# A dense feed-forward stage: seven-step quantization, residuals added out of PSUM, another order on ACT

## The chip, the cores and the metric

The program runs on one core of one Trainium2 chip, as one launch. The metric is the device time of one execution in microseconds. The engines named below are PE (TensorE), DVE (VectorE), ACT (ScalarE), POOL (GpSimd) and SP (SyncE, which only issues transfers here). Each engine works through its own queue in order; engines wait for one another by semaphores.

## What is computed

Two transformer layers of 4096 rows of 256 numbers, each sublayer followed by a residual and a layer norm. The edit lies in layer 0: the output projection and norm of its attention, and its feed-forward part with blockwise 4-bit quantization of activations and weights.

```python
def fp4_quant_dequant(x):                       # blocks of 16 along the last dim
    xb = x.reshape(shape[:-1] + (shape[-1] // BLOCK, BLOCK))
    scale = jnp.max(jnp.abs(xb), axis=-1, keepdims=True) / 6.0
    scale = jnp.maximum(scale, jnp.float32(1e-12))
    xn = xb / scale
    idx = jnp.searchsorted(_MID, jnp.abs(xn))
    q = _GRID[idx] * jnp.sign(xn) * scale       # grid 0, .5, 1, 1.5, 2, 3, 4, 6
...
gate = fp4_linear(x, w_gate)                    # 256 -> 704
y = fp4_linear(x, w_up)                         # 256 -> 704
h = jax.nn.silu(gate) * y
return fp4_linear(h, w_down)                    # 704 -> 256
...
x = _layernorm(x + _L0_attn_ref(...), axis=-1)
x = _layernorm(x + _L0_ffn_ref(...), axis=-1)
```

## The kernel before

The program has five stages in a row: a prologue, the attention of layer 0, the dense stage (`stage_dense`, the one that is edited), linear attention with the router, and the experts. The order of the work is written out by hand: each engine has a block of code that is its queue, and a fixed order of waits in it. Nothing plans or moves it.

The dense stage works on 32 tiles of 128 rows, four tiles to a chunk (`TPC` = 4), eight chunks. A first tile of a chunk is t = 0 in the code, a fourth tile t = 3. For a tile i:

- Eight tiles ahead (`FAR`), PE transposes the attention's heads into `ps_da` (`turn_heads`, L1313), ACT copies them to `d_aT` (`heads`, L1427), and PE makes the out product into `ps_dy` (`out_rows`): first an identity matmul of the residual `x` (L1320), then the product with `wo` (L1323). ACT copies the sum to `d_z` (`kept`, L1434), DVE takes its statistics (`stats_z`, L1555). `ps_dy` is one buffer.
- Once a chunk, in a first tile, DVE gathers the four means (`gather_z`, L1566), ACT takes the roots (`root_z`, L1439, with a table load), DVE inverts (`invert_z`, L1576), and ACT normalizes four tiles into `x1` (`norm_z`, L1449). The same exists for the second norm, two chunks behind (`gather_d`, `root_d`, `invert_d`, `norm_d`).
- DVE quantizes the chunk's rows in nine steps of 1024 columns, four in the second tile and five in the third (`quantize_rows`, `QSTEPS`); in the fourth tile PE transposes the result, half into `ps_da` and half into `ps_dd` (`turn_rows`, L1334), and ACT copies it to `d_xs` (`rows`, L1464).
- PE makes the up projection into `ps_du` (`up`, L1344), ACT takes SiLU of the gate half (`silu`, L1470), DVE multiplies into `d_h` (L1619) and quantizes it in nine steps of 704 columns (`quantize_hidden`, L1186 to L1202). Between step 1 and step 2 stand the statistics of other tiles. PE transposes the result (`turn_hidden`, L1354), ACT copies it to `d_hT` (`hidden`, L1478).
- PE makes the down product into `ps_dd` (`down`): an identity matmul of `x1` (L1360), then the product (L1364). ACT copies the sum to `d_zd` (`summed`, L1487), and DVE takes its statistics (`stats_d`, L1560).

In the first three tiles of a chunk PE does heads, up projection of the next tile, hidden transposes, out product, down product; in the fourth the up projection comes after rows and out product, since it needs the next chunk's rows. The steps of a quantization are numbered from 0, as in the code. POOL adds a bias to each loaded chunk of `x` (`add_bias`, L1232), when SP's transfer of it has landed. Weights are quantized with the same nine steps inside the attention stage.

Of the kernel before, what the change touches and what calls it, by code (L numbers as in the profile page):

```python
# [49 lines left out]
    "d_": "load0 load1 w xb atr aev y zc zbn zag zroot zneg znorm qa qtr xsev up silu h q tr trev down zd "  # L50
# [976 lines left out]
QUANT_STEPS = 9  # L1027
HALF = WROWS * D // 2
# [145 lines left out]
QSTEPS = ((0, 0), (0, 4), (4, 9), (9, 9))  # L1174


def quantize_step(dve, done, base, k, x, out, scale, inv, v, m):
# [19 lines left out]
    elif k == 6:  # L1197
        dve.scalar_tensor_tensor(v, v, NUDGE, m, ALU.mult, ALU.add).then_inc(done, 1)
    elif k == 7:
        dve.tensor_tensor(m, v, m, ALU.subtract).then_inc(done, 1)  # L1200
    else:
        dve.tensor_tensor(blocks(out), blocks(m), wide(scale), ALU.mult).then_inc(done, 1)  # L1202
# [43 lines left out]
def stage_dense(nc, g, a, lc):  # L1246

    with ExitStack() as ctx:
# [24 lines left out]
        QS = QUANT_STEPS  # L1273

        gu = [(kc, r0, min(4, WROWS - r0)) for kc in range(KC) for r0 in range(0, WROWS, 4)]

# [8 lines left out]
        with nc.Block() as block:  # L1285
            @block.sync
            def _(sp):
                for c in range(2, CHUNKS):
                    sp.wait_ge(s["y"], up_to((c - 1) * TPC))
                    load_chunk(sp, g, a, held, c)  # L1290
# [14 lines left out]
            def _(pe):  # L1305
# [10 lines left out]
                def out_rows(k):  # L1316
                    c, t = divmod(k, TPC)
                    pe.wait_ge(s["zc"], up_to(k))
                    pe.wait_ge(s["xb"], up_to(c + 1))
                    pe.matmul(ps_y[:, 0:D], ident[:], x[:, c % 2, t, :], start=True, stop=False)  # L1320
                    pe.wait_ge(s["aev"], up_to(k + 1))
                    for kc in range(KC):
                        mm = pe.matmul(ps_y[:, 0:D], aT[:, k % 2, kc, :], wo[:, kc, :], start=False, stop=(kc == KC - 1))  # L1323
# [33 lines left out]
                def down(i, turned):  # L1357
                    pe.wait_ge(s["zd"], up_to(i))
                    pe.wait_ge(s["xsev"], up_to(2 * turned))
                    pe.matmul(ps_d[:, 0:D], ident[:], x1[:, i, :], start=True, stop=False)  # L1360
                    for f in range(FT):
                        if f % (FT // 2) == 0:
                            pe.wait_ge(s["trev"], up_to(2 * i + f // (FT // 2) + 1))
                        mm = pe.matmul(ps_d[:, 0:D], hT[0:rows_of(f), i % 2, f, :], wdn[0:rows_of(f), f, :],  # L1364
                                       start=False, stop=(f == FT - 1))
                    mm.then_inc(s["down"], 1)

                def turn_up(n):
                    kc, r0, many = gu[n]
                    pe.wait_ge(sw["q"], up_to(2 * QS))  # L1370
# [21 lines left out]
                for f in range(FT):  # L1392
                    pe.wait_ge(sw["q"], up_to(3 * QS))
# [28 lines left out]
            def _(act):  # L1422
# [6 lines left out]
                def kept(k):  # L1429
                    c, t = divmod(k, TPC)  # L1430
                    act.wait_ge(s["y"], up_to(k + 1))
                    if c >= 2:
                        act.wait_ge(s["znorm"], up_to((c - 1) * TPC))
                    act.activation(z[:, c % 2, t, :], ps_y[:, 0:D], ACT.Copy).then_inc(s["zc"], 1)  # L1434

# [29 lines left out]

                def silu(i):
# [15 lines left out]
                def summed(i):  # L1482
                    c, t = divmod(i, TPC)
                    act.wait_ge(s["down"], up_to(i + 1))
                    if c >= 2:
                        act.wait_ge(s["dnorm"], up_to((c - 1) * TPC))
                    act.activation(zd[:, c % 2, t, :], ps_d[:, 0:D], ACT.Copy).then_inc(s["zd"], 1)  # L1487

                act.wait_ge(s["eps"], up_to(1))
                heads(0)  # L1490
                for k in range(TPC):
                    if k + 1 < TPC:
                        heads(k + 1)
                    kept(k)
                root_z(0)
                norm_z(0)
                heads(TPC)
                for k in range(TPC, 2 * TPC):
                    if k + 1 < 2 * TPC:
                        heads(k + 1)  # L1500
                    kept(k)
# [6 lines left out]
                for i in range(NT):  # L1508
                    c, t = divmod(i, TPC)
                    if t == 0:  # L1510
                        if c + 1 < CHUNKS:
                            root_z(c + 1)
                        if c >= 2:
                            root_d(c - 2)
                        if c + 1 < CHUNKS:
                            norm_z(c + 1)
                    if i + FAR < NT:
                        heads(i + FAR)
                    if t == TPC - 1 and c + 1 < CHUNKS:
# [3 lines left out]
                    if t == TPC - 1 and i + FAR < NT:  # L1523
                        kept(i + FAR)
# [1306 lines left out]
```

## Time and profile before

| | |
|---|---|
| median of three runs | 3313.53 us (3309.25 to 3314.63) |
| span of the profiled execution | 3309.0 us |
| the profiled execution's own time | not recorded beside its span |
| dense stage, from its first transposes to its last norm | about 411 us |
| its eight chunks | chunk 0 from 1821.6 us, chunks 1 to 5 from 1864.7, 6 from 2103.5, 7 from 2151.9, end 2197.4 |

Time inside the span is counted from its first instruction. A window's row gives the busy time of each engine in that stretch; an engine that is busy for nearly all of it may set its length, and one that isn't was waiting for something. PE's times are modelled, as matmuls overlap. A row of the timeline gives the start and the length of one instruction or of a few alike, and, in brackets, how long the engine was idle before it and what ended that.

### The profile page before, as it was taken

How to read it: one execution, taken by the hardware profiler on the slowest of the kernel's cores; microseconds unless marked ns; L12 is line 12 of the kernel's file. 1: busy time of each engine (PE TensorE's matmuls, PEld its weight loads, DVE VectorE, ACT ScalarE, POOL GpSimd, SP SyncE). 2: the span in 40 equal slices, each digit the busy share in tenths (PEclk: the TensorE clock that was granted, in tenths of full speed). 3: DMA queues.
4: the chain of work that ended last, by engine and by line, in shares of the span. 5: the costliest groups of instructions: out<-in, count | busy, mean ns of one | idle time of the engine just before them, and what ended most of it. 6: DMA issues, size and time to landing. Idle time of an engine off the chain costs nothing. (4 is left out here: it accounts for less than half of the span.)

```text
span 3309.0 us, 66579 instructions
## 1 busy us (share of the span) xinstructions
PE 3030.8 (92%) x23204; PEld 1717.3 (52%) x23205; DVE 2421.6 (73%) x6512; ACT 1804.5 (55%) x2265; POOL 1437.6 (43%) x737
## 2 busy tenths in 40 slices
PE   4679999999999999999977999889999968999997
PEld 2233333333333333333323555556776747999996
DVE  5689999999999999999974888855665553333334
ACT  5236888888888888888875343332332323111112
POOL 3337787878787878787863000000011131111110
PEclk8788999999999999999998999989999979999999
DMA  5874443322344333224521011030000015555555
GB/s 138 196 217 98 96 91 83 83 71 57 93 95 95 85 87 76 76 61 94 99 66 30 13 26 30 0 102 1 14 18 20 21 47 194 181 184 178 186 176 204
DMA packets 201716, 304.68 MB, mean 92 GB/s; under 512 B 86208, under 2 KB 150560, under 8 KB 199264
## 3 DMA queue, kind: packets, MB, share of 16 engines
q1 hardware_dynamic: 192224, 277.73, 32.0%
q0 software_dynamic: 7632, 22.16, 1.9%
q8 instruction: 161, 2.64, 0.3%
q10 hardware_dynamic: 1584, 1.21, 0.1%
q14 instruction: 115, 0.94, 0.1%
HBM read 238.91 MB, written 62.13 MB: 91 GB/s over the span
## 5 line engine op out<-in xcount | busy, mean ns | idle before, releaser
L904 DVE CUSTOM_DVE_ANT_0 ps_r<-ps_r,toep 128x512 f32<-128x512 f32 x1894 | 1252.7, 716 | 70.2 <-PE ps_r L833 30.7
L1009 ACT ACTIVATE prob<-ps_s,csc 128x1024 f32<-128x1024 f32 x768 | 831.5, 1118 | 165.7 <-PE ps_s L857 143.7
L963 POOL TENSOR_TENSOR tb<-tb,toep 128x1024 f32<-128x1024 f32 x240 | 568.6, 2369 | 264.1 <-ACT tb L999 235.6
L833 PE MATMUL ps_r<-w 96*128 96x512 bf16 x1894 | 647.1, 383 | 8.0 <-DVE mp L904 4.1
L966 POOL TENSOR_TENSOR tb<-tb,mb 128x1024 f32<-128x1024 f32 x256 | 613.6, 2397 | 62.4 <-DVE tb L917 43.6
L873 PE MATMUL ps_o<-prob,vp 128*32 128x256 f32 x8192 | 550.4, 386 | 1.2 <-ACT prob L1006 0.9
L833 PEld LDWEIGHTS ps_r<-w 96*128 96x128 bf16 x1894 | 181.6, 97 | 403.3 <-DVE mp L904 256.4
L873 PEld LDWEIGHTS ps_o<-prob,vp 128*32 128x32 f32 x8192 | 214.2, 109 | 271.9 <-issue 179.2
L1773 POOL DMA_INDIRECT slots_scratch<-l_xh,l_place x64 | 63.3, 989 | 649.8 <-PE ps_lr L1799 415.6
L857 PE MATMUL ps_s<-p 120*128 120x512 bf16 (+1 forms) x1024 | 305.3, 382 | 27.8 <-DVE tb L917 15.4
L857 PE MATMUL ps_s<-w 120*128 120x512 bf16 (+1 forms) x1024 | 306.6, 381 | 10.2 <-ACT tb L999 9.2
L2583 ACT ACTIVATE e_aT<-e_u 128x1024 f32<-128x1024 f32 x71 | 75.0, 1057 | 421.2 <-DVE e_u L2652 421.2
L1006 ACT ACTIVATE prob<-tb 128x1024 f32<-128x1024 f32 x256 | 272.0, 1063 | 2.4 <-POOL tb L966 2.4
L2620 POOL DMA_INDIRECT ytok_scratch<-e_y,e_name x71 | 69.4, 978 | 463.7 <-DVE e_y L2698 463.7
L2527 PEld LDWEIGHTS ps_eu<-e_hT,moe_w 128*128 128x128 f32 x2272 | 266.0, 193 | 7.8 <-DVE e_hT L2643 4.3
L2527 PE MATMUL ps_eu<-e_hT,moe_w 128*128 128x128 f32 x2272 | 266.7, 276 | 3.6 <-DVE e_hT L2643 3.6
L904 DVE DVE_READ_ACCUMULATOR2_ANT mp<- 128x1 f32 x1894 | 266.1, 140 | 0.0
L999 ACT ACTIVATE tb<-ps_s 128x1024 f32<-128x1024 f32 x240 | 247.1, 1030 | 31.6 <-PE ps_s L857 30.3
L2545 PE MATMUL ps_ed<-w,e_aT 128*128 x1136 | 257.0, 379 | 0.8 <-DVE e_y L2698 0.8
L2652 DVE TENSOR_TENSOR e_u<-ps_eu,moe_cols 128x1024 f32<-128x1024 f32 x71 | 87.0, 1225 | 210.0 <-PE ps_eu L2527 210.0
L2545 PEld LDWEIGHTS ps_ed<-w,e_aT 128*128 128x128 f32 x1136 | 210.3, 190 | 26.9 <-issue 1.2
L2238 DVE TENSOR_TENSOR l_sm<-ps_ls,l_tri 128x256 f32<-128x256 f32 x256 | 95.4, 417 | 105.8 <-PE ps_ls L1884 53.0
(331 smaller groups left out, 3736.3 us busy)
## 6 DMA issues: line engine op xcount, KB each, us to landing
moe_w<-in_W_dram SPq DMA_DIRECT2D x71, 1024.0 KB
w<-scr_scratch SPq DMA_DIRECT2D x176, 192.0 KB
mb<-mrow_scratch SPq DMA_DIRECT2D x16, 2048.0 KB, 7.6
scr_scratch<-part SPq DMA_DIRECT2D x64, 384.0 KB, 7.2
p<-scr_scratch SPq DMA_DIRECT2D x112, 192.0 KB
w<-scr_scratch SPq DMA_DIRECT2D x80, 128.0 KB
moe_pt<-slots_scratch SPq DMA_DIRECT2D x72, 132.0 KB, 2.1
vscr_scratch<-vsb SPq DMA_DIRECT2D x8, 1024.0 KB, 10.5
```

Source lines behind the costliest of these rows:

```text
L833: pe.matmul(ps_r[:, bank, :], buf[:, hh, 0, qt * P:(qt + 1) * P], buf[:, hh, 1, kc * CH:(kc + 1) * CH], start=True, stop=True)\
L857: mm = pe.matmul(ps_s[:, n % 2, hh, :], buf[0:rows, hh, KEY, kb * P:(kb + 1) * P], buf[0:rows, hh, var, qb * CH:(qb + 1) * CH], start=True ...
L873: mm = pe.matmul(out.rearrange("p (j c) -> p j c", c=P), vp[whose.par][:, kb, hh, :], prob[:, m % RING, hh, :].rearrange("p (j f c) -> p f ...
L904: dve.tensor_tensor_reduce(ps_r[:, bank, :], ps_r[:, bank, :], toep[:, col:col + CH], 1.0, -3.0e38, ALU.mult, ALU.max, mp[:, whose.par, hh ...
L963: pool.tensor_tensor(tb[:, k % DIAGS], tb[:, k % DIAGS], toep[:, col:col + CH].unsqueeze(1) .broadcast_to([P, 2, CH]), ALU.mult).then_inc( ...
L966: pool.tensor_tensor(tb[:, k % DIAGS], tb[:, k % DIAGS], mb[:, this.par, :, qb * CH:(qb + 1) * CH], ALU.add).then_inc(s["less"], 1)
L999: act.activation(tb[:, k % DIAGS], ps_s[:, (mine - 1) % 2], ACT.Copy).then_inc(s["copied"], 1)
L1006: act.activation(prob[:, n % RING], tb[:, k % DIAGS], ACT.Exp).then_inc(s["exp"], 1)
L1009: act.activation(prob[:, n % RING], ps_s[:, mine % 2], ACT.Exp, scale=csc[:, qb * TB + kb:qb * TB + kb + 1]).then_inc(s["exp"], 1)
L2238: dve.tensor_tensor(sm[:, k % 2, i:i + HG // 2], ps_s[:, k % 2, i:i + HG // 2], tri[:].unsqueeze(1).broadcast_to([P, HG // 2, P]), ALU.mul ...
L2527: mm = pe.matmul(ps_u[:, tile.par, f, :], w1[:, tile.par, kc, f * P:(f + 1) * P], hT[:, kc, :], start=(kc == 0), stop=(kc == KC - 1), skip ...
L2545: mm = pe.matmul(ps_d[:, 0:D], aT[:, this.par, f, :], w["w2"][:, bass.ds(e, 1), f, :].rearrange("p a n -> p (a n)"), start=(f == 0), stop= ...
```

## The change

Activations are quantized in seven steps on DVE instead of nine (`quantize_short`): the scaled values are multiplied by the nudge in step 3, ACT writes the magnitudes times 2^22 into `m` (`size_rows`, `size_hidden`), and two combined steps take the maximum with a floor and subtract. The weights keep nine steps. The statistics that stood behind step 1 stand behind step 3. Both residuals are no longer matmuls: DVE adds them while it empties PSUM, in `stats_z` and `stats_d`, and the copies `kept` and `summed` on ACT go. On ACT the copy of the heads comes first in each tile, then the magnitudes, then the roots; `norm_z` moves to the end of a chunk's first tile and `norm_d` to the end of the second tile. SP's load of a chunk waits for a residual addition where it waited for an out product. In the stage's start, the rows of chunk 0 and their magnitude stand ahead of the heads of chunk 1 on ACT.

```diff
-QSTEPS = ((0, 0), (0, 4), (4, 9), (9, 9))
+QSTEPS = ((0, 0), (0, 4), (4, 7), (7, 7))
...
+def quantize_short(dve, done, sized, base, sizes, k, x, out, scale, inv, v, m):
...
+    elif k == 3:
+        dve.scalar_tensor_tensor(blocks(v), blocks(x), NUDGE, wide(inv), ALU.mult, ALU.mult).then_inc(done, 1)
+    elif k == 4:
+        dve.wait_ge(sized, up_to(sizes))
+        dve.scalar_tensor_tensor(v, m, FLOOR, v, ALU.max, ALU.subtract).then_inc(done, 1)
+    elif k == 5:
+        dve.scalar_tensor_tensor(m, m, FLOOR, v, ALU.max, ALU.subtract).then_inc(done, 1)
     else:
         dve.tensor_tensor(blocks(out), blocks(m), wide(scale), ALU.mult).then_inc(done, 1)
...
                 for c in range(2, CHUNKS):
-                    sp.wait_ge(s["y"], up_to((c - 1) * TPC))
+                    sp.wait_ge(s["zc"], up_to(2 * (c - 1) * TPC - 1))
                     load_chunk(sp, g, a, held, c)
...
                 def out_rows(k):
-                    c, t = divmod(k, TPC)
-                    pe.wait_ge(s["zc"], up_to(k))
-                    pe.wait_ge(s["xb"], up_to(c + 1))
-                    pe.matmul(ps_y[:, 0:D], ident[:], x[:, c % 2, t, :], start=True, stop=False)
+                    pe.wait_ge(s["zc"], up_to(max(0, 2 * k - 1)))
                     pe.wait_ge(s["aev"], up_to(k + 1))
...
                     pe.wait_ge(s["xsev"], up_to(2 * turned))
-                    pe.matmul(ps_d[:, 0:D], ident[:], x1[:, i, :], start=True, stop=False)
...
+                def size_hidden(i):
+                    act.wait_ge(s["q"], up_to(QS * i + 4))
+                    act.activation(mf[:], vf[:], ACT.Abs, scale=HALVES).then_inc(s["size"], 1)
...
                 root_z(0)
                 norm_z(0)
-                heads(TPC)
+                size_rows(0)
                 for k in range(TPC, 2 * TPC):
-                    if k + 1 < 2 * TPC:
-                        heads(k + 1)
-                    kept(k)
+                    heads(k)
...
                     if i + FAR < NT:
                         heads(i + FAR)
+                    size_hidden(i)
+                    if t == 2 and c + 1 < CHUNKS:
+                        size_rows(c + 1)
+                    if t == 0 and c + 1 < CHUNKS:
+                        root_z(c + 1)
+                    if t == 0 and c >= 2:
+                        root_d(c - 2)
...
                 def stats_z(k):
                     c, t = divmod(k, TPC)
-                    dve.wait_ge(s["zc"], up_to(k + 1))
-                    dve.bn_stats(stz[:, t, :], z[:, c % 2, t, :]).then_inc(s["zbn"], 1)
+                    dve.wait_ge(s["y"], up_to(k + 1))
...
+                    dve.tensor_tensor(z[:, c % 2, t, :], ps_y[:, 0:D], x[:, c % 2, t, :], ALU.add).then_inc(s["zc"], 1)
+                    dve.wait_ge(s["zc"], up_to(2 * k + 1))
+                    dve.bn_stats(stz[:, t, :], z[:, c % 2, t, :]).then_inc(s["zc"], 1)
...
                 def stats_d(i):
                     c, t = divmod(i, TPC)
+                    dve.wait_ge(s["down"], up_to(i + 1))
...
+                    dve.tensor_tensor(zd[:, c % 2, t, :], ps_d[:, 0:D], x1[:, i, :], ALU.add).then_inc(s["zd"], 1)
...
-                        if k == 1:
+                        if k == 3:
                             if i >= 2:
                                 stats_d(i - 2)
                             if i and i - 1 + FAR < NT:
                                 stats_z(i - 1 + FAR)
```

ACT's queue in a first tile, in the kernel before (L1439 `root_z`, L1444 `root_d`, L1449 `norm_z`, L1427 `heads`, L1470 `silu`, L1478 `hidden`, L1434 `kept`, L1455 `norm_d`):

```order
L1439 ACT_TABLE_LOAD
L1439 ACTIVATE d_rz<-d_mvz,d_eps 128x4
L1444 ACTIVATE d_rd<-d_mvd,d_eps 128x4
L1449 ACTIVATE x<-d_z,d_nz,d_rz 128x256 x4
L1427 ACTIVATE d_aT<-ps_da 128x256
L1470 ACT_TABLE_LOAD
L1470 ACTIVATE d_sg<-ps_du 128x704
```

And in the changed kernel, where L1460 is `heads`, L1498 `size_hidden`, L1465 and L1470 the roots, L1504 `silu`, L1512 `hidden` and L1475 `norm_z`:

```order
L1460 ACTIVATE d_aT<-ps_da 128x256
L1498 ACTIVATE d_mf<-d_vf 128x704
L1465 ACT_TABLE_LOAD
L1465 ACTIVATE d_rz<-d_mvz,d_eps 128x4
L1470 ACTIVATE d_rd<-d_mvd,d_eps 128x4
L1504 ACT_TABLE_LOAD
L1504 ACTIVATE d_sg<-ps_du 128x704
L1512 ACTIVATE d_hT<-ps_dt 128x384
L1512 ACTIVATE d_hT<-ps_dt 128x256
L1512 ACTIVATE d_hT<-ps_dt 64x128
L1475 ACTIVATE x<-d_z,d_nz,d_rz 128x256 x4
```

The heads stand ahead of the roots, a magnitude stands between them, and the four norms stand at the tile's end. Each has two table loads.

DVE's queue in a fourth tile, in the kernel before (L1619 makes `d_h`, L1560 and L1555 are the two statistics, the rest are the nine steps):

```order
L1619 TENSOR_TENSOR d_h<-d_sg,ps_du 128x704
L1186 TENSOR_REDUCE d_fsc<-d_h 128x44
L1188 TENSOR_SCALAR d_fsc<-d_fsc 128x44
L1560 BN_STATS d_std<-d_zd 128x6
L1555 BN_STATS d_stz<-d_z 128x6
L1190 RECIPROCAL d_fsc<-d_fsc 128x44
L1192 TENSOR_TENSOR d_vf<-d_h,d_fsc 128x704
L1194 TENSOR_SCALAR d_mf<-d_vf 128x704
L1196 TENSOR_SCALAR d_mf<-d_mf 128x704
L1198 SCALAR_TENSOR_TENSOR d_vf<-d_vf,d_mf 128x704
L1200 TENSOR_TENSOR d_mf<-d_vf,d_mf 128x704
L1202 TENSOR_TENSOR d_hq<-d_mf,d_fsc 128x704
```

And in the changed kernel (L1585 and L1576 are the additions out of PSUM):

```order
L1646 TENSOR_TENSOR d_h<-d_sg,ps_du 128x704
L1217 TENSOR_REDUCE d_fsc<-d_h 128x44
L1219 TENSOR_SCALAR d_fsc<-d_fsc 128x44
L1221 RECIPROCAL d_fsc<-d_fsc 128x44
L1223 SCALAR_TENSOR_TENSOR d_vf<-d_h,d_fsc 128x704
L1585 TENSOR_TENSOR d_zd<-ps_dd,x 128x256
L1587 BN_STATS d_std<-d_zd 128x6
L1576 TENSOR_TENSOR d_z<-ps_dy,w 128x256
L1578 BN_STATS d_stz<-d_z 128x6
L1226 SCALAR_TENSOR_TENSOR d_vf<-d_mf,d_vf 128x704
L1228 SCALAR_TENSOR_TENSOR d_mf<-d_mf,d_vf 128x704
L1230 TENSOR_TENSOR d_hq<-d_mf,d_fsc 128x704
```

Two steps on 704 columns are gone, and two additions of 256 columns stand with their statistics two steps later.

PE's queue in the same tile of the changed kernel, with the semaphores it waits for (L1368 `turn_rows`, L1357 `out_rows`, L1378 `up`):

```order
L1368 MATMUL ps_da<-ident,d_xq 128x128 [waits d_aev,d_qa]
L1368 MATMUL ps_da<-ident,d_xq 128x128 x3
L1368 MATMUL ps_dd<-ident,d_xq 128x128 [waits d_zd]
L1368 MATMUL ps_dd<-ident,d_xq 128x128 x3
L1357 MATMUL ps_dy<-w,d_aT 128x256 [waits d_aev,d_zc]
L1357 MATMUL ps_dy<-w,d_aT 128x256
L1378 MATMUL ps_du<-wgu,d_xs 128x512 [waits d_xsev,d_h]
```

The order is that of the kernel before without the identity matmul; `d_zd` and `d_zc`, which ACT's copies raised before, are raised by the two DVE additions.

## Rows read from the trace of the kernel before

**Rows 1.** The page's first line.

```profile
span 3309.0 us, 66579 instructions
```

**Rows 2.** Windows by chunk: stretch, length, busy us (count) by engine, clock, DMA, GB/s.

```profile
1786.00:1821.60 35.60, 28.60 (x120) 20.59 (x120) 19.21 (x29) 14.55 (x32) 5.41 (x2) 0.86 0.29 60
1821.60:1864.70 43.10, 39.13 (x137) 24.09 (x138) 37.70 (x60) 15.08 (x33) 0.00 (x0) 0.92 0.11 22
1864.70:2103.50 238.80, 218.69 (x842) 141.56 (x841) 204.70 (x339) 91.79 (x205) 14.62 (x17) 0.97 0.09 20
2103.50:2151.90 48.40, 40.48 (x138) 23.75 (x137) 38.41 (x67) 15.94 (x34) 0.00 (x0) 0.93 0.00 1
2151.90:2197.40 45.50, 38.22 (x147) 23.42 (x145) 31.67 (x64) 19.32 (x42) 0.00 (x0) 0.98 0.00 1
```

**Rows 3.** Waits in 1821 to 2193: total us, times, longest.

```profile
PE ps_dy L1323 <- ACT d_aT L1427: 15.2, 6, 4.0
...
PE ps_da L1334 <- DVE d_xq L1202: 7.3, 7, 1.8
```

**Rows 4.** Timeline of PE, first tile of chunk 3: start, length, instruction, idle before.

```profile
1970.59 2.08 PE L1323 MATMUL ps_dy<-w,d_aT 128*128 128x256 f32 x4 [2.93 <-ACT d_aT L1427]
```

**Rows 5.** Timeline of PE, fourth tile of chunk 2.

```profile
1952.08 0.60 PE L1320 MATMUL ps_dy<-w,ident 128*128 128x256 f32 x2
1952.51 1.03 PE L1323 MATMUL ps_dy<-w,d_aT 128*128 128x256 f32 x4
1953.38 4.89 PE L1344 MATMUL ps_du<-wgu,d_xs 128*128 128x512 f32 x12
```

**Rows 6.** Timeline of DVE, the same fourth tile.

```profile
1951.01 0.88 DVE L1619 TENSOR_TENSOR d_h<-d_sg,ps_du 128x704 f32<-128x704 f32 x1
...
1952.94 0.42 DVE L1560 BATCH_NORM_STATS2 d_std<-d_zd 128x6 f32<-128x256 f32 x1
...
1954.98 0.53 DVE L1194 TENSOR_SCALAR d_mf<-d_vf 128x704 int32<-128x704 int32 x1
...
1956.10 0.89 DVE L1198 SCALAR_TENSOR_TENSOR d_vf<-d_vf,d_mf 128x704 f32<-128x704 f32 x1
...
1959.09 0.89 DVE L1619 TENSOR_TENSOR d_h<-d_sg,ps_du 128x704 f32<-128x704 f32 x1 [0.18 <-ACT d_sg L1470]
```

**Rows 7.** Groups by line and shape: count, then busy us, mean ns, idle before.

```profile
L1006 ACT ACTIVATE prob<-tb 128x1024 f32<-128x1024 f32 x256 | 272.0, 1063 | 2.4 <-POOL tb L966 2.4
L2238 DVE TENSOR_TENSOR l_sm<-ps_ls,l_tri 128x256 f32<-128x256 f32 x256 | 95.4, 417 | 105.8 <-PE ps_ls L1884 53.0 <-PE ps_lo L1910 51.2
...
L1470 ACT ACTIVATE d_sg<-ps_du 128x704 f32<-128x704 f32 x32 | 24.2, 757 | 107.4 <-PE ps_du L1344 107.3
```

**Rows 8.** Timeline of DVE, rows of chunk 3 quantized in chunk 2's second and third tiles.

```profile
1934.80 1.21 DVE L1186 TENSOR_REDUCE d_asc<-x 128x64 f32<-128x1024 f32 x1
...
1938.01 0.88 DVE L1619 TENSOR_TENSOR d_h<-d_sg,ps_du 128x704 f32<-128x704 f32 x1
...
1945.83 0.69 DVE L1194 TENSOR_SCALAR d_ma<-d_va 128x1024 int32<-128x1024 int32 x1
...
1947.28 1.22 DVE L1198 SCALAR_TENSOR_TENSOR d_va<-d_va,d_ma 128x1024 f32<-128x1024 f32 x1
```

**Rows 9.** Timeline of DVE, first tile of chunk 3.

```profile
1963.95 0.38 DVE L1566 BATCH_NORM_AGGREGATE d_mvz<-d_stz 128x2 f32<-128x6 f32 x4
```

**Rows 10.** Timeline of the stage's start, DVE, POOL and PE.

```profile
1804.24 1.23 DVE L1192 TENSOR_TENSOR d_va<-x,d_asc 128x1024 f32<-128x1024 f32 x1
1804.62 3.06 POOL L1232 TENSOR_TENSOR w<-w 128x1024 f32<-128x1024 f32 x1 [18.89 <-DMA w<-in_x_dram]
...
1811.51 0.60 PE L1396 MATMUL ps_dt<-ident,w 128*128 128x128 f32 x4
...
1815.85 4.96 PE L1344 MATMUL ps_du<-wgu,d_xs 128*128 128x512 f32 x12 [0.83 <-ACT d_xs L1464]
```

**Rows 11.** Timeline of DVE, first tile of chunk 3, beside the bias addition.

```profile
1960.93 2.32 DVE L1188 TENSOR_SCALAR d_fsc<-d_fsc 128x44 f32<-128x44 f32 x1
```

More of the change, by code:

```diff
@@ L1200, in quantize_step @@
         dve.tensor_tensor(m, v, m, ALU.subtract).then_inc(done, 1)
+    else:
+        dve.tensor_tensor(blocks(out), blocks(m), wide(scale), ALU.mult).then_inc(done, 1)
+def quantize_short(dve, done, sized, base, sizes, k, x, out, scale, inv, v, m):
+    p, n = x.shape[0], x.shape[1]
+    blocks = lambda t: t.rearrange("p (b k) -> p b k", k=BLK)
+    wide = lambda t: t.unsqueeze(2).broadcast_to([p, n // BLK, BLK])
+    if k:
+        dve.wait_ge(done, up_to(base + k))
+    if k == 0:
+        dve.tensor_reduce(scale, blocks(x), AX.X, ALU.max, apply_absolute_value=True).then_inc(done, 1)
+    elif k == 1:
+        dve.tensor_scalar(scale, scale, 1.0 / 6.0, 1e-12, ALU.mult, ALU.max).then_inc(done, 1)
+    elif k == 2:
+        dve.reciprocal(inv, scale).then_inc(done, 1)
+    elif k == 3:
[5 more added lines that the diff above has]
+        dve.scalar_tensor_tensor(m, m, FLOOR, v, ALU.max, ALU.subtract).then_inc(done, 1)
     else:
@@ L1272, in stage_dense, with sizes_to_hidden, sizes_to_rows @@
         FAR = 2 * TPC
-        QS = QUANT_STEPS
+        QS = SHORT_STEPS
+        WQ = QUANT_STEPS
         gu = [(kc, r0, min(4, WROWS - r0)) for kc in range(KC) for r0 in range(0, WROWS, 4)]
+        def sizes_to_hidden(i):
+            return i + 2 + min(CHUNKS - 1, len(range(2, i, TPC)))
+        def sizes_to_rows(c):
+            return TPC * (c - 1) + 3 + c + 1 if c else 1
         def up_bank(n):
@@ L1480, in hidden @@
                         ins.then_inc(s["trev"], 1)
[L1482 to L1487, printed above, removed]
                 act.wait_ge(s["eps"], up_to(1))
-                heads(0)
                 for k in range(TPC):
-                    if k + 1 < TPC:
-                        heads(k + 1)
-                    kept(k)
+                    heads(k)
                 root_z(0)
                 norm_z(0)
-                heads(TPC)
+                size_rows(0)
                 for k in range(TPC, 2 * TPC):
-                    if k + 1 < 2 * TPC:
-                        heads(k + 1)
-                    kept(k)
+                    heads(k)
                 act.wait_ge(sw["ev"], up_to(len(gu)))
@@ L1633, in _ @@
                                 gather_d(CHUNKS - 2)
-                        if k == 6 and t == 0:
+                        if k == 5 and t == 0:
                             if c + 1 < CHUNKS:
@@ L1638, in _ @@
                                 invert_d(c - 2)
[L1639 removed]
+                        if k == 5 and i == NT - 1:
                             invert_d(CHUNKS - 2)
```

53 lines of the change are left out of this document (23 added, 30 removed).

## Prediction

> **What bounds the kernel now.** The page's first line gives a span of 3309.0 us [rows 1]; the time of the profiled execution outside its span is not recorded. The three runs go from 3309.25 to 3314.63, median 3313.53: the span is 0.14% under the median. I make the sum in microseconds of this trace and take it off the median. A measurement of this kernel can tell about 0.2% (6.6 us) from no change.
>
> I read the windows by chunk first [rows 2]. The edited stage is 411 us, an eighth of the span: a start of 35.6 us, chunk 0 with 43.1, chunks 1 to 5 with 238.8 (47.8 each), chunk 6 with 48.4, and chunk 7 with the end, 45.5. In chunks 1 to 5 PE is busy 218.7 us and DVE 204.7: two nearly full engines that take turns waiting. The waits [rows 3] say where. PE waits for the transposed heads (d_aT) 15.2 us in 6 times, each in the first tile of a chunk, because ACT does root and norms before it copies the heads; and for the quantized rows (d_xq) 7.3 us in 7 times, in the fourth tile. The first is dearer than its length. After 2.93 us of idle the four products of the rows took 2.08 us [rows 4], against 1.03 in the fourth tile [rows 5]: half speed, so the granted clock had fallen to the lower of its two levels, 1.2 GHz for 2.4. The windows' mean clock is 0.92 to 0.97 in the chunks [rows 2].
>
> **The change, part by part: DVE.** A fourth tile holds only the tile's own work: 8.08 us from one d_h to the next, 0.18 of it waiting, so 7.90. From step 4 to the first step that stays are 1.12 us [rows 6]: the two steps that go. Two additions out of PSUM come; the nearest row is a 128x256 addition out of PSUM, 417 ns [rows 7], with some 0.05 us until its dependent statistics start: 0.94 for two. New tile: 7.90 - 1.12 + 0.94 = 7.72 us. The rows' quantization is 3.21 us in the second tile and 5.18 in the third; the latter loses 1.45 and becomes 3.73 [rows 6, 8]. The first tile has gathers and inversions besides; four means took 0.38 us [rows 9], three more such groups make it 1.1 (estimate). DVE for three tiles: 3 x 7.72 + 1.1 + 3.21 + 3.73 = 31.2 us.
>
> **PE.** Two identity products go from each tile; one takes 0.43 us, from 1952.08 to 1952.51 [rows 5]. That is 3.4 us per chunk, and ACT no longer copies the sums. With the heads ahead of the roots, the first-tile stall goes too. PE's busy time per chunk, 218.7 / 5 = 43.7, stretches at half speed included, becomes 40.3 [rows 2]. Laid end to end, PE reaches the rows' transposes in the fourth tile about 0.8 us before DVE delivers the rows (estimate), so DVE sets the 31.2.
>
> **ACT.** The magnitudes are not in the old trace. The nearest rows are SiLU on 128x704, 757 ns, and 128x1024 out of SBUF, 1063 ns [rows 7]. I take 0.76 and 1.06. Cover on DVE: between step 3 and step 4 stand two additions and two statistics, about 1.6 us; magnitude and two handoffs of 0.05 need 0.86. So nothing is exposed while ACT comes to it at once; without cover it costs 0.86 per tile. DVE waits there with everything else of its tile queued behind it, and PE waits for that.
>
> **The new wait.** In the fourth tile PE does the rows' transposes; their second half overwrites ps_dd, and the next out product overwrites ps_dy. Before, ACT had emptied both long ago. Now they are emptied by DVE additions that stand behind step 3 of this very tile. After d_h, step 4 began 3.97 us later; without the two statistics, which overlap other steps (0.42 each by row, 0.55 together), step 3 ends at 3.42 [rows 6]. First addition done at 3.85, second at 4.65; then the out product, 0.87 us, then from the up projection's start to the next d_h 5.71 us, 1953.38 to 1959.09 [rows 5, 6]; with 0.2 for handoffs 11.4. Chunk: 31.2 + 11.4 = 42.6. PE idles some 3 us meanwhile, where it waited 1.0 on average. That is as long as the idle that took the clock down, so I expect half speed behind it: the out product pays 1.05 again [rows 4, 5], the start of the up projection a little: 1.2 us. **Chunk 43.8**, from 42.6 (clock holds) to 46.2 (half speed for half of the up projection, 2.4 more, half of its 4.89 us [rows 5]).
>
> **The start.** The four rows of chunk 1 now need DVE to empty ps_dy, but DVE first finishes the rows of chunk 0, and ACT does that magnitude before it copies the heads. Without identity products the start reaches the norms about 1.5 us earlier (half of 4 x 0.86 at half speed; DVE limits the rest). Step 3 began at 1804.24 and took 1.23 [rows 10], so it now ends at 1804.0; magnitude to 1805.1, three steps of 3.73 to 1808.9. Then the first addition, and three pairs of product and addition in turn at 1.55 (1.03 + 0.42 + handoffs): the last product ends at 1813.5, where the next job began at 1811.51 [rows 10]. So 2 us later, and more at half speed after the longer idle: I take 3, bounds 1 to 6. The up projection at 1815.85 [rows 10] moves by as much.
>
> SP loads a chunk after an addition now, and not after a product; it has about four tiles of lead before the heads are needed, so nothing. Norms later: the rows need them at the end of the second tile, some 5 us after they are done; nothing, and the heads wait for them if that cover is gone.
>
> **The sum** (gain against the trace): chunks 1 to 5, 238.8 - 5 x 43.8 = 19.8. Chunk 0 has no statistics of the down product in two tiles and fewer of the rows: about 41.9, gain 1.2 (-1 to 2.4). Chunk 6 has no heads: 31.2 - 1.6, and a fourth tile without the out product but with the row copies on its path, 10.8 and 1.4 for the clock: 41.8, gain 6.6 (4 to 8). Chunk 7 and the end: the down product waits there for ACT behind the up projection anyway, so dropping the identity is worth nothing; the last tile saves the two steps and one ACT handoff, and the last hidden rows come earlier: 2.5 (1 to 4, estimates from 1.12 and the handoffs). Start: -3.0. Together 27.1: **3286 us.**
>
> **Rivals.** A: the forecast. B: the clock holds through the 3 us. For it: idles of 1.0 in the fourth tile left the out product at 1.03 [rows 3, 5]; against it: 2.93 did not [rows 4]. Then 42.6 per chunk: 25.8 + 2.4 + 7.9 + 2.5 - 3.0 = 35.6, 3278 us. C: half speed holds through half of the up projection: 46.2 per chunk, 7.8 - 1.2 + 4.2 + 2.5 - 3.0 = 10.3, 3303 us.
>
> D: GpSimd's bias addition and DVE get in each other's way. In the first tile of a chunk a small DVE step lasted 2.32 us beside it [rows 11]; but a DVE step with two SBUF tensors kept its 1.23 us beside it, and GpSimd took 3.06 [rows 10]. The addition falls later now, into the second tile, where no DVE step of the first kind stands, so I count nothing. If the additions and combined steps there were held as long, four chunks would pay 2.35 each on DVE's path: 9.4 us, 3296 us. (The Trainium skill, GPSIMD Engine Reference, section 8, Key points, says that GpSimd contends with DVE instructions that have two SBUF inputs as well as with the two-port modes, which speaks against this change, since its new steps have two. By that rule D happens; by row 1804.24 it is GpSimd that pays.)
>
> E, on the other side: the magnitudes come late. ACT's queue is in order, and the heads stand ahead of the magnitude; they wait for PE's transposes, which stand behind the previous down product. Spare is 1.6 - 0.86 = 0.75 us, and in the second tile the heads end just when step 3 does. Where they come over 0.75 us late in every tile, each exposes up to 0.86, 32 x 0.86 = 27.5, and the rows 8 x 1.1 = 8.8: 36 us back, 3322 us. Against it: a DVE that slips lets PE catch up, so it limits itself. That a magnitude costs a table load is excluded by the program: each chunk holds two, as before.
>
> F: C, with 8 us more in the chunks where the additions wait for the down product as the statistics did for the sums: 3309 us, no change.
>
> **How the numbers follow.** A 0.50, B 0.14, C 0.13, D 0.07, E 0.08, F 0.08. Faster 0.84 (A to D), same 0.08, slower 0.08. The range is to hold A to D with the bounds of start and end: B less 6 is 3272, C is 3303; outside lie E and F, 0.16.
>
> **What would show it.** Chunks of 43 to 45 us. d_h to d_h of 7.7 to 8 us in a tile without rows. No wait of ps_dy for d_aT in first tiles; in fourth tiles a PE wait of about 3 us for d_zd and d_z, with the next products at half speed. d_vf's step 4 without a wait for ACT; if it waits, E. DVE steps of over 2 us beside GpSimd would be D. In the start, three out products each waiting for d_z. I am wrong if the chunk stays above 47 us, or if first tiles wait elsewhere for as long.

## The result, and the profile after

The changed kernel takes 3295.66 us (median of 4 runs, 3293.24 to 3297.76) against 3313.57 (4 runs, 3309.25 to 3314.63): ratio 0.9951, 95% interval 0.9938 to 0.9965. It is faster by 17.9 us where 27 was forecast, inside the range. The traces agree: the span is 3291.5 against 3309.0 us [rows 1].

The work ahead of the stage ends up to 7 us earlier or later from one profiled execution to the next. So below "the stage" is the time inside one trace from the first transposition of heads to the first product of the next stage that is no transposition: 414.55 us before, 397.41 after. It is one execution of each kernel, so a difference of a few us between two stages counts only where the timed ratios show it too. Windows of the kernel after, one for each of [rows 2] (start, chunk 0, chunks 1 to 5, chunk 6, chunk 7 with the end; same columns):

```profile
1786.00:1827.70 41.70, 28.63 (x104) 19.51 (x103) 20.15 (x35) 12.97 (x26) 4.96 (x2) 0.68 0.24 51
1827.70:1869.60 41.90, 36.61 (x125) 22.12 (x126) 34.36 (x55) 16.75 (x31) 0.33 (x1) 0.92 0.00 0
1869.60:2093.80 224.20, 206.85 (x762) 127.08 (x761) 188.85 (x330) 96.54 (x190) 15.99 (x17) 0.95 0.11 26
2093.80:2137.30 43.50, 37.99 (x129) 21.99 (x129) 35.02 (x61) 18.40 (x35) 0.00 (x0) 0.92 0.00 1
2137.30:2180.10 42.80, 35.43 (x135) 21.57 (x133) 30.03 (x62) 20.28 (x40) 0.00 (x0) 0.98 0.00 1
```

Against [rows 2] the start is 6.1 us longer at a clock of 0.68 (0.86 before), chunk 0 is 1.2 shorter, chunks 1 to 5 14.6, chunk 6 4.9 and the end 2.7. By tiles, chunks 1 to 5 gain 22.6 us in the first tiles, 8.6 in the second and 8.3 in the third, and lose 24.9 in the fourth. Waits of TensorE from 1786 to 2183 us, with the start, the answer to [rows 3]:

```profile
PE ps_dd L1368 <- DVE d_zd L1585: 19.4, 7, 3.0
PE ps_da L1350 <- ACT d_aT L1460: 8.4, 2, 7.9
```

The first tiles' wait for the head (15.2 us) is gone; the fourth tiles wait for the sums instead, 19.4 us in 7 times. The 7.9 us lie in the start, whose rows stand against those of [rows 10] (timeline of PE):

```profile
1805.03 0.69 PE L1350 MATMUL ps_da<-ident,w 128*128 128x128 f32 x2 [7.93 <-ACT d_aT L1460]
...
1809.88 2.08 PE L1357 MATMUL ps_dy<-w,d_aT 128*128 128x256 f32 x4 [2.03 <-DVE d_z L1576]
...
1815.07 2.08 PE L1357 MATMUL ps_dy<-w,d_aT 128*128 128x256 f32 x4 [0.52 <-DVE d_z L1576]
...
1821.94 4.96 PE L1378 MATMUL ps_du<-wgu,d_xs 128*128 128x512 f32 x12 [0.83 <-ACT d_xs L1490]
```

The out products wait for d_z and run at half speed, and the first up product starts at 1821.94 (1815.85 before). Timeline of PE in chunk 2's fourth tile, the answer to [rows 5]:

```profile
1945.28 0.66 PE L1368 MATMUL ps_da<-ident,d_xq 128*128 128x128 f32 x4 [0.19 <-DVE d_xq L1230]
1948.94 0.72 PE L1368 MATMUL ps_dd<-ident,d_xq 128*128 128x128 f32 x4 [3.00 <-DVE d_zd L1585]
1949.72 2.08 PE L1357 MATMUL ps_dy<-w,d_aT 128*128 128x256 f32 x4
1951.59 5.50 PE L1378 MATMUL ps_du<-wgu,d_xs 128*128 128x512 f32 x12
```

Behind 3.00 us of idle the out product took 2.08 us, the half-speed figure of [rows 4], and the up product 5.50 instead of 4.89. DVE waits for this: its next d_h, the first of chunk 3, comes after 5.08 us of idle. Rows of DVE and of GpSimd (POOL) from the start and from chunk 3's first two tiles:

```profile
1804.81 2.10 DVE L1226 SCALAR_TENSOR_TENSOR d_va<-d_ma,d_va 128x1024 f32<-128x1024 f32 x1 [1.19 <-ACT d_ma L1494]
...
1957.91 0.89 DVE L1646 TENSOR_TENSOR d_h<-d_sg,ps_du 128x704 f32<-128x704 f32 x1 [5.08 <-ACT d_sg L1504]
...
1969.30 2.92 DVE L1223 SCALAR_TENSOR_TENSOR d_vf<-d_h,d_fsc 128x704 f32<-128x704 f32 x1
```

```profile
1802.88 2.94 POOL L1260 TENSOR_TENSOR w<-w 128x1024 f32<-128x1024 f32 x1 [17.29 <-DMA w<-in_x_dram]
...
1969.12 2.35 POOL L1260 TENSOR_TENSOR w<-w 128x1024 f32<-128x1024 f32 x1 [41.12 <-DMA w<-in_x_dram]
```

The step at 1969.30 takes 0.89 us elsewhere and 2.92 here; it began 0.18 us after GpSimd's bias addition and ended 0.75 after it. In the start the step at 1804.81 takes 2.10 us, 1.22 elsewhere. In the three other chunks with an addition a step of 0.87 us takes 1.47 or 1.48. This is case D, which was to show itself by "DVE steps of over 2 us beside GpSimd".

### The profile page after: what moved, and what is told of

Same layout as the page of the kernel before. It is cut to its first block and busy times, and to the rows that moved or that the text cites. A ratio compares the mean times of both kernels' runs of the same rounds, so it can differ in the third digit from the quotient of the medians.

```text
span 3291.5 us, 66289 instructions
## 1 busy us (share of the span) xinstructions
PE 3012.1 (92%) x23076; PEld 1698.2 (52%) x23077; DVE 2398.5 (73%) x6496; ACT 1811.8 (55%) x2241; POOL 1438.2 (44%) x737
## 5 line engine op out<-in xcount | busy, mean ns | idle before, releaser
L966 POOL TENSOR_TENSOR tb<-tb,mb 128x1024 f32<-128x1024 f32 x256 | 613.3, 2396 | 62.3 <-DVE tb L917 43.5
L1378 PE MATMUL ps_du<-wgu,d_xs 128*128 128x512 f32 (+1 forms) x384 | 166.7, 586 | 6.4 <-DVE d_h L1646 4.8
```

Of the source, the lines that this page charges most:

```text
L966: pool.tensor_tensor(tb[:, k % DIAGS], tb[:, k % DIAGS], mb[:, this.par, :, qb * CH:(qb + 1) * CH], ALU.add).then_inc(s["less"], 1)
L1378: mm = pe.matmul(ps_u[:, lo:hi], xs[:, c % 2, kc, t * P:(t + 1) * P], wgu[:, kc, lo:hi], start=(kc == 0), stop=(kc == KC - 1), skip_group_ ...
```

## The experiments

All times are device microseconds; ratios are against the kernel before, run on the same chip. The kernel before took 3309.51 us beside e1 to e4, 3308.75 beside e6 to e9 and 3308.30 beside e10 to e12, so the ratios compare the runs and the medians do not. "Start" goes to the first d_h, "chunks 1-5" from the fifth d_h to the 25th.

| run | median | ratio | stage | start | chunks 1-5 |
|---|---|---|---|---|---|
| before | 3313.57 | | 414.55 | 35.67 | 238.81 |
| after | 3295.66 | 0.9951 | 397.41 | 41.94 | 224.14 |
| e1 sums early in fourth tile | 3279.43 | 0.9905 | 377.47 | 41.94 | 204.60 |
| e2 start reordered | 3288.97 | 0.9934 | 393.69 | 37.31 | 225.26 |
| e3 no bias addition | 3281.68 | 0.9916 | 386.55 | 38.62 | 216.09 |
| e4 TensorE kept busy | 3281.89 | 0.9911 | 386.32 | 41.67 | 216.84 |
| e6 order alone on before | 3282.64 | 0.9920 | 386.14 | 35.67 | 218.04 |
| e8 late bias | 3283.24 | 0.9922 | 384.13 | 38.71 | 217.62 |
| e9 head behind roots | 3293.71 | 0.9949 | 393.04 | 41.63 | 219.23 |
| e10 norms early | 3318.60 | 1.0029 | 423.85 | 41.62 | 243.29 |
| e11 made to meet | 3294.23 | 0.9955 | 396.98 | 38.66 | 225.60 |
| e12 e6 with late bias | 3279.24 | 0.9908 | 383.14 | 35.45 | 216.44 |
| e7 e1, e2 and late bias | 3251.69 | 0.9824 | 357.38 | 34.12 | 200.53 |

**Is it GpSimd? (e3, e8, e11)** e3 leaves the addition out:

```diff
-    pool.tensor_tensor(d["x"][:, c % 2], d["x"][:, c % 2], d["bo"]...., ALU.add)
-        .then_inc(s["xb"], 1)
+    pool.sem_inc(s["xb"], 1)
```

> Against the kernel after, the addition of the output bias to the rows by GpSimd (one instruction of 2.4 to 3.1 us for each of chunks 2 to 7) is left out; the result is computed without that bias in these chunks. My theory: a DVE instruction with two inputs in the chip's SBUF that starts while the addition runs is held until it ends (0.89 us became 2.92 us at 1969.30 in the trace of the kernel after, 0.87 became 1.47 and 1.48 three times more), and the tile in which that happens is 0.6 to 2.0 us longer; in chunks 1 to 5 these sum to 4.2 us, in all 4 to 5 us: the time is 3290.5 to 3292 us. Rival: the holds are in slack and the second tiles are long for another reason: 3295 to 3296 us.

It gave 10.9 us in the stage, twice the theory: 3.3 in the start, 4.2 in the second tiles, which is what the theory had summed, and 3.4 in the fourth tiles, where the clock fell less. (The edit leaves the bias out in all eight chunks; the first two additions lie ahead of the stage, where nothing moved: from the start of the last attention products to the first transposition it is 6.76 us with the edit, 6.72 without.) My sum had counted the held steps alone. That the 3.4 us are the meetings' is not shown: the fourth tiles of e3 and of e8, below, differ by 2.5 us without a held step in either. e8 keeps the addition and moves it to where DVE idles:

```diff
                 for c in range(2, CHUNKS):
+                    if c == 2:
+                        pool.wait_ge(s["qa"], up_to(QS))
+                    else:
+                        pool.wait_ge(s["q"], up_to(QS * TPC * (c - 2)))
                     add_bias(pool, g, held, c)
```

> The kernel after with all of its work; only the start of GpSimd's bias addition is moved: from the arrival of the rows (second tile of a chunk) to the end of the fourth tile's quantization, where DVE waits 5 us for the next up product, and for the first of them behind the quantization of the first rows. Theory, from the run without the addition (dense stage, from its first transposition to the first product of the stage behind it, 386.55 us, where the kernel after takes 397.41; start 38.6 against 41.9, chunks 1 to 5 216.1 against 224.1): it is the meeting with DVE's instructions that costs, not the addition, so the stage takes 386 to 388 us and the time is 3282 to 3286 us. Rival: half of the gain or more was that the addition's own transfers or its wait by DVE were gone: 392 us or more in the stage, 3289 us or more.

384.13 us: all of it comes back without leaving out work, and 2.4 us more than in e3, which lie in the fourth tiles. e11 makes the two meet on purpose, in the third tile (the edit against e8):

```diff
-                        pool.wait_ge(s["q"], up_to(QS * TPC * (c - 2)))
+                        pool.wait_ge(s["q"], up_to(QS * (TPC * (c - 3) + 2) + 2))
```

> The run with the late bias addition (stage 384.13 us), with GpSimd's start moved on purpose to the third tile of a chunk, at the end of DVE's second quantization step, so that DVE's fourth step (two SBUF inputs, 0.89 us) begins some 0.4 us after the addition. Theory: that step is held until the addition ends, so it lasts 2.5 to 2.9 us, the third tile of five chunks grows by 1.5 to 2.0 us, and the stage by 7 to 10 us plus what the clock does: 391 to 396 us. Rival: the two share the access, each slower, as in the rows of the kernel before (1.23 us beside 3.06): the step takes under 1.3 us and the stage stays within 2 us, 384 to 386 us.

Timelines of DVE and of POOL, third tile of chunk 2:

```profile
1935.89 0.43 DVE L1221 RECIPROCAL d_fsc<-d_fsc 128x44 f32<-128x44 f32 x1
1936.35 2.68 DVE L1223 SCALAR_TENSOR_TENSOR d_vf<-d_h,d_fsc 128x704 f32<-128x704 f32 x1
1938.96 0.41 DVE L1589 TENSOR_TENSOR d_zd<-ps_dd,x 128x256 f32<-128x256 f32 x1
```

```profile
1935.94 2.35 POOL L1260 TENSOR_TENSOR w<-w 128x1024 f32<-128x1024 f32 x1 [42.87 <-DVE d_fsc L1219]
```

The step lasts 2.68 us for 0.89, the third tile 13.13 for 11.35, and the stage is 12.9 us longer than e8's, just over the theory's 391 to 396: five times 1.8 in the third tiles, the other 3.8 in the fourth tiles. Held steps are shown as the cause of the longer tiles. The clock's part goes with them (granted clock 0.75 to 0.87 in all five fourth tiles behind a held step, in e8 0.87 in four of seven and 1.00 in three), but how the one leads to the other was not traced.

**What does the clock cost? (e4)** Products that nobody reads fill TensorE's wait:

```diff
+                def keep_warm(i):
+                    pe.wait_ge(s["h"], up_to(i + 1))
+                    for _ in range(6):
+                        pe.matmul(ps_u[:, 0:D], ident[:], wgu[:, 0, 0:D], ...)
...
+                            if c:
+                                keep_warm(TPC * c - 1)
                             pe.wait_ge(s["zd"], up_to(sums))
```

> Against the kernel after, six products of 256 columns whose result nobody reads are put into TensorE's queue in the fourth tile of each chunk from the second on, between the two halves of the transposition, where TensorE waits 3.0 us for the sums (L1368). My theory: the wait stays, but the granted clock does not fall behind it, so that the out product takes 1.03 us instead of 2.08 and the up product of the fourth tile 4.9 instead of 5.5 to 6.5 us: 1.7 to 2.5 us for each of 7 chunks, 12 to 17 us in all where nothing else ends later, so 3279 to 3285 us. Rival 1: the clock is not what ends the fourth tile (DVE's quantization is), so the out and up products are shorter and the time is the same: 3295 us. Rival 2: the filling itself ends later than the sums and delays them: 0.5 to 1 us for each chunk, 3299 to 3303 us.

Timeline of PE, fourth tile of chunk 3 (L1363 is the filling):

```profile
1993.95 2.86 PE L1363 MATMUL ps_du<-wgu,ident 128*128 128x256 f32 x12
1996.81 0.66 PE L1375 MATMUL ps_dd<-ident,d_xq 128*128 128x128 f32 x4
1997.60 1.13 PE L1357 MATMUL ps_dy<-w,d_aT 128*128 128x256 f32 x4
1998.57 4.89 PE L1385 MATMUL ps_du<-wgu,d_xs 128*128 128x512 f32 x12
```

The out product takes 1.13 us, the up product 4.89, and the fourth tile 11.27 in six chunks and 11.14 in the seventh, where the kernel after has 12.3 to 13.7; the granted clock in these tiles is 1.00 for 0.75 to 0.87. The clock is worth 12.4 us in the fourth tiles; the stage is 11.1 shorter, as one second tile has a longer held step there (12.98 us for 11.43). The clock does not fall each time: without held steps (e8) three fourth tiles of seven show 11.1 to 11.3 us and four 12.8 to 13.0.

**Does the wait itself cost? (e1, e2)** In e1 DVE takes the sums of the fourth tile ahead of its d_h, and ACT the rows ahead of the magnitudes (DVE's part of the edit):

```diff
+                    if t == TPC - 1:
+                        stats_d(i - 2)
+                        if i - 1 + FAR < NT:
+                            stats_z(i - 1 + FAR)
                     dve.wait_ge(s["silu"], up_to(i + 1))
```

> Against the kernel after, one thing is moved: in the fourth tile of each chunk DVE adds the down residual and the next out residual ahead of its quantization steps, not behind step 3, and ACT copies the rows of the next chunk ahead of the magnitudes. My theory: TensorE's wait for the sums at L1368 (7 times, 3.0 us each in the trace of the kernel after) goes, and with it the half-speed stretch behind it (out product 2.08 us, up product 5.47 to 6.47 us where 4.89 is full speed: 1.7 to 2.5 us for each chunk). That is 4.7 to 5.5 us for each of 7 chunks where TensorE can take it all; a chunk then takes about 39 to 40 us instead of 43.9 to 46.8, and the time is 3262 to 3275 us (20 to 33 us under the kernel after). Rival: DVE has all of its work on the path in the fourth tile, and the sums taken ahead only push the quantization behind; then the wait moves from L1368 to the down product of the fourth tile, the chunk stays at 43 to 44 us, and the time is 3290 to 3300 us.

The stage loses 19.9 us and the timed median 15 by the ratios, both under the theory's 20 to 33. TensorE's waits for the sums are gone. The fourth tile falls from 12.8 us (chunks 1 and 2) to 7.2; the third pays 1.6 of that, as the two sums now lie in it, and the last chunk's third 4.4, since there the sum waits 5.4 us for a down product that is late. In e2, ACT evacuates the second chunk's heads ahead of norms and magnitudes, and DVE adds its sums ahead of and between the rows' steps (DVE's part of the edit):

```diff
+                stats_z(TPC)
                 for k in range(QS):
                     quantize_rows(0, k)
-                for k in range(TPC, 2 * TPC):
-                    stats_z(k)
+                    if k in (0, 3, 4):
+                        stats_z(TPC + 1 + (0, 3, 4).index(k))
```

> Against the kernel after, only the start is changed: ACT evacuates the head of tile 4 behind the roots, ahead of norms and magnitudes, and the other three heads ahead of the magnitudes; DVE adds the out residual of tile 4 ahead of the quantization of the first rows and the other three between its steps. My theory: the start lost 6.1 us against the kernel before (first up product at 1827.73 instead of 1821.64 in the traces) because the out products of the second chunk wait for sums that stand behind seven quantization steps, and then run at half speed (three of 2.08 us); with the sums earlier the first up product starts 6 to 10 us earlier and the time is 3286 to 3290 us. Rival: the start waits for the magnitudes and the quantization themselves, which are now three or four instructions later, and the first up product starts no earlier or up to 3 us later: 3295 to 3299 us.

Timeline of PE, the last out product of the start and the first up product:

```profile
1805.46 2.08 PE L1357 MATMUL ps_dy<-w,d_aT 128*128 128x256 f32 x4 [3.27 <-DVE d_z L1577]
...
1813.72 7.19 PE L1378 MATMUL ps_du<-wgu,d_xs 128*128 128x512 f32 x12 [0.78 <-ACT d_xs L1490]
```

(The 1827.73 and 1821.64 in the theory are the times of the first d_h.) Counted from the first transposition, the first up product starts 6.9 us earlier, as the theory said. But the out product ahead of it still waits 3.27 us, the up product takes 7.19 us where it took 4.96, and so the first d_h comes only 4.6 us earlier. By the ratios the gain is 5.6 us, just under the theory's 6 to 10.

**Which part of the change gave the gain? (e6, e9, e10, e12)** e6 is the kernel before with ACT's new order alone, in the chunks and not in the start:

```diff
+                    if i + FAR < NT:
+                        heads(i + FAR)
                     if t == 0:
                         ...
-                        if c + 1 < CHUNKS:
-                            norm_z(c + 1)
-                    if i + FAR < NT:
-                        heads(i + FAR)
...
-                    if t == 0 and c >= 2:
+                    if t == 0 and c + 1 < CHUNKS:
+                        norm_z(c + 1)
+                    if t == 1 and c >= 2:
                         norm_d(c - 2)
```

> The kernel before with one part of the change alone: ACT takes the head ahead of the two roots in the first tile of each chunk, and the norms stand later (of z at the end of the first tile, of the down residual in the second tile); quantization and residuals are as before. Theory: the wait of the out product for the head (15.2 us in 6 waits in the kernel before) goes, with the half-speed stretch behind it, but DVE's steps, which set the other three tiles, stay as they are: 2 to 3 us for each of 6 chunks, 12 to 18 us in all, 3292 to 3298 us. Rival: in the first tile DVE is behind as well, so that the wait moves from the head to DVE and under 5 us come out: 3304.5 to 3310 us.

The order alone gives 28.4 us in the stage, twice what I expected and more than the whole change; the ratios agree (0.9920 for 0.9951, their intervals apart). Four of chunks 1 to 5 take 43.3 us, at a clock of 1.00. A window over chunks 1 to 5 of e12 (below), columns as in [rows 2]:

```profile
1861.10:2077.60 216.50, 211.39 (x842) 138.64 (x841) 198.88 (x340) 92.05 (x205) 16.93 (x18) 1.00 0.10 22
```

TensorE is busy 211.39 of 216.50 us, and the other 5.1 are its five waits for the rows: but for the 1.0 us by which DVE is behind in the third tile, TensorE sets the chunk here. e9 undoes one piece on the kernel after:

```diff
-                    if i + FAR < NT:
+                    if t and i + FAR < NT:
                         heads(i + FAR)
                     size_hidden(i)
...
+                    if t == 0 and i + FAR < NT:
+                        heads(i + FAR)
```

> The kernel after with one part undone: in the first tile of each chunk ACT takes the head behind the two roots again (with the magnitudes ahead of both, since the roots now stand behind a sum that waits for DVE's fourth step). Theory: the out product of the first tile waits 3 to 4 us for the head again in 6 chunks and runs at half speed behind that, so 12 to 24 us come back: 3305 to 3319 us. Rival: in the kernel after the first tile is set by DVE, which has slack for the head: under 5 us, 3293 to 3300 us.

My theory fell: the roots ahead of the head cost nothing, the first tiles stay at 8.2 to 8.9 us and the ratio is that of the kernel after (0.9949 for 0.9951). e10 is e9 with norm_z(c + 1) ahead of the head too:

> The kernel after with ACT's whole row of the kernel before ahead of the first tile's head: two roots and the four norms of z (2.1 us), with the magnitudes ahead of them. With this run, the run of the order alone on the kernel before, and the two kernels there are all four cases of the order and of the other parts (dense stage 414.55 without either, 386.14 order alone, 397.41 both). Theory: what the order removes is the norms ahead of the head, since the roots alone cost nothing in the kernel after (393.04): the head comes 2 to 4 us later than the out product needs it, so the first tile of chunks 0 to 5 grows from 8.9 to 11 to 13 us: stage 406 to 420 us, 3300 to 3316 us. Rival: the first tile is set by DVE, the late head is covered, and the stage stays at 393 to 399 us: 3289 to 3297 us.

Timelines of ACT and of PE, first tile of chunk 2 in e10:

```profile
1926.78 2.07 ACT L1475 ACTIVATE x<-d_z,d_nz,d_rz 128x256 f32<-128x256 f32 x4 [1.66 <-DVE d_nz L1607]
1928.76 0.36 ACT L1460 ACTIVATE d_aT<-ps_da 128x256 f32<-128x256 f32 x1
```

```profile
1929.27 1.66 PE L1357 MATMUL ps_dy<-w,d_aT 128*128 128x256 f32 x4 [2.48 <-ACT d_aT L1460]
```

The norms wait 1.66 us for DVE's inversion and hold the head behind them. The first tiles grow to 10.9 to 12.1 us, as expected; the second grow too, to 12.5 to 14.0 in chunks 1 to 6, which I had not expected, and so the stage ends above the theory's 420. DVE's waits from 1870 to 2113 us, which is chunks 1 to 5, and the timeline of TensorE's down products in chunk 2's first and second tile show why:

```profile
DVE d_zd L1587 <- PE ps_dd L1397: 11.4, 5, 2.9
```

```profile
1931.71 5.33 PE L1397 MATMUL ps_dd<-wdn,d_hT 128*128 128x256 f32 x12 [0.79 <-ACT d_hT L1512]
...
1943.50 2.98 PE L1397 MATMUL ps_dd<-wdn,d_hT 128*128 128x256 f32 x12
```

Behind the late out product the down product starts late and takes 5.33 us for 2.98, and DVE's sum in the second tile waits for it. So with the norms ahead of the head the rest of the change is slower than the kernel before, by 9.3 us in the stage (ratio 1.0029, interval 1.0016 to 1.0042). That is not the whole order undone: the magnitudes, the norms of the down residual and the start keep their new places. e12 takes the meeting out of e6, with the edit of e8:

> The kernel before with the order of ACT alone (stage 386.14 us) and with GpSimd's addition at the end of the fourth tile. It shows what the meetings cost with the old quantization, and so what the seven steps and the residual additions by DVE are worth without them (384.13 in the kernel after with the late addition). Theory: with the order alone TensorE sets the chunk (43.3 us in four of five chunks, nearly no wait), so a meeting costs only where it is longest: stage 383 to 386 us, chunks 43.3; then the two other parts of the change are worth 0 to 2 us as they stand. Rival: the meeting in the first tile (1.59 and 1.91 us for a step of 0.19) is on the path: 5 to 8 us less, 378 to 381 us, and the other parts cost time by themselves.

383.14 us, against 384.13 in e8: with next to no meetings (0.3 us in each of five chunks are left in e12), the seven steps and DVE's residuals together are worth nothing on top of the order. They were not tried apart. The meetings themselves cost 3.0 us with the old quantization (e6 to e12) and 13.3 with the new (the kernel after to e8).

**All three repairs (e7).** The edits of e1 (not in the last chunk), of e2 and of e8:

> The kernel after with three edits, all work kept: the sums of the fourth tile ahead of its quantization (not in the last chunk, where the run of this edit gave 13.6 us instead of 9.3 to one tile), the earlier heads and sums in the start, and the bias addition at the end of the fourth tile. Theory: the gains lie in different places and add. Start 36 to 37.5 us (41.9 in the kernel after), six chunks of 38.4 to 39.9 and a first of 38.4, last chunk and end as in the kernel after: the dense stage takes 362 to 370 us (397.4), and the time is 3258 to 3266 us. Rival: in a fourth tile without idle time on DVE the addition meets DVE's next quantization as before, 1 to 2 us for each chunk: 3268 to 3276 us.

3251.69 us, ratio 0.9824 (0.9811 to 0.9838): better than the theory and 42 us under the kernel after by the ratios. The theory's terms, added up, give 351 to 361 us for the stage and not 362 to 370; it took 357.38, with a shorter start (34.12) and chunks 1 to 5 a little longer (39.7 to 40.2) than expected. Chunks 1 to 5 of e7:

```profile
1858.60:2059.20 200.60, 195.98 (x763) 121.65 (x762) 186.84 (x330) 96.99 (x190) 17.05 (x18) 1.00 0.13 29
```

The clock holds (1.00), and the 40.1 us of a chunk hold 39.2 of TensorE. Against e12 each chunk is 3.2 us shorter, and TensorE's busy time 3.1 us: here the dropped products pay. What the shorter quantization adds is not shown; DVE's busy time falls from 198.88 to 186.84 us.

## Why the prediction was right, and where it was not

- **The chunk's sum held.** 31.2 us for three tiles on DVE: 8.86 + 10.84 + 11.35 = 31.05 where nothing meets (e8). The fourth tile's 11.4 with the clock up: 11.27 (e4). The wait of 3 us on the sums, and half speed behind it, came as told. Without the meetings (e8) every term lies near its forecast: start +3.0 (forecast +3), chunk 0 40.8 (41.9), chunks 1 to 5 a gain of 21.2 (19.8), chunk 6 41.1 (41.8), end 2.75 (2.5); in all 30.4 (27.1).
- **The clock's term was small.** 1.2 us was forecast; where the clock fell it cost 1.6 to 1.7 in e8 and up to 2.5 in the kernel after, because the half speed reached into the up product (5.50 to 6.47 us). It lies between cases A and C. That the mean chunk of e8 (43.5 us) came so near the 43.8 is in part luck: the clock cost more than forecast where it fell, but it fell in three of these five chunks only.
- **The step that failed is rival D**, for which I "count nothing". I read from 1804.24 in [rows 10] that GpSimd pays. That step had begun 0.38 us ahead of the addition; a step that begins after it pays itself (2.92, 2.68 us). Two rows of the kernel before say so: the step of [rows 11], 2.32 us where it takes 0.19 elsewhere, began 0.06 us after an addition, and the next step of DVE behind 1804.24, which I passed over, takes 0.69 elsewhere (timeline of POOL, then of DVE in the start):

```profile
1960.87 2.35 POOL L1232 TENSOR_TENSOR w<-w 128x1024 f32<-128x1024 f32 x1 [45.69 <-DMA w<-in_x_dram]
```

```profile
1805.50 2.72 DVE L1194 TENSOR_SCALAR d_ma<-d_va 128x1024 int32<-128x1024 int32 x1
```

  So the additions held DVE in the kernel before too: 2.0 us in the start and 1.5 to 2.1 in the first tiles of four chunks, 9.0 in all, against 4.7 in the kernel after. What changed is the place. The change moved the loads, and so the addition, from the first tile, where TensorE waited for the head anyway, into the second, which DVE sets. And it reached into the start, which lost 6.3 us where 6 was the bound. (The Trainium skill, SBUF — State Buffer, section "Who interferes with whom", says that whichever of the two issues first keeps the shared port for the whole instruction. The trace agrees both ways: GpSimd 3.06 us for 2.35 in [rows 10], DVE 2.92 for 0.89 here.)
- **D's price was near by luck.** It was 9.4 us for four chunks, held as long as the addition. One step was held 2.0 us and three 0.6, 3.8 in all; the rest of e3's 10.9 lies in the start, in a 0.5 us hold beside a later GpSimd instruction and in the fourth tiles. Of the 10 us between the forecast 27.1 and the stage's 17.1, the start has 3.3, chunk 6 1.8 and chunks 1 to 5 have 5.1: 4.3 of longer second tiles and 2.9 of clock, less 2.0 by which the tiles were otherwise under the forecast.
- **The gain was laid to too many parts.** I let the order, the dropped products and the shorter DVE chain all pay for one chunk of 43.8. The order alone gives 43.3 by another bound, TensorE; the other parts took work off both engines and handed it back as the wait in the fourth tile, so that the 31.2 + 11.4 came true without paying. And what kept the head back in the first tile, which I laid to "root and norms", is the norms by e9 and e10; the roots cost nothing.
- **Magnitudes (case E)** stayed hidden. Waits of DVE from chunk 0 to the end, and the group of the magnitudes by shape:

```profile
DVE d_vf L1226 <- ACT d_mf L1498: 0.6, 1, 0.6
```

```profile
L1498 ACT ACTIVATE d_mf<-d_vf 128x704 f32<-128x704 f32 x32 | 25.3, 790 | 62.8 <-DVE d_vf L1223 62.8
```

  One wait of 0.6 us in all; an instruction took 790 ns where 0.76 us was taken. In e7, where ACT copies the rows ahead of the magnitude, DVE waits for it up to 0.9 us, 7.1 us in 8 waits.

## What to carry to other kernels

When a change moves the moment at which a buffer comes free, follow the transfer to the engine that works on what it brings, and look which instructions stand there: the one that begins second waits. Price the parts of a change alone as well as together; a sum that fits the whole does not say which part pays. An engine that empties a buffer for two others should do it ahead of its own long chain, above all where the waiting engine is TensorE, which also pays by its clock.

## What had not been expected of the hardware

- Taking the meetings away gave more than the time for which they held DVE: 10.9 us in e3 and 13.3 in e8, where the held time was 4.2 in chunks 1 to 5 and 0.9 in the start. The rest lies in the start and in whether the clock fell in the fourth tiles, and that varies by itself: of the fourth tiles in chunks 1 to 5 of e3 three took 12.96 us and two 11.27, with the same instructions.
- Useless work can pay: the filling of e4 made the stage 11.1 us shorter.
